# Two stage borders of a fused mixture-of-experts and attention kernel: gathers issued in the block before

## What was changed

Rows for the first four experts (eight indirect DMAs) are gathered at the end of dispatch's block, into tiles that both blocks share; VectorE makes the lists as soon as the list matmuls are done, ahead of the slots and weights of the tokens. The eight gathers of attention's first half stand at the end of the experts' block, after its output stores have landed. In the third block the first half's rows are then added tile by tile, each with its statistics; TensorE does 45 instead of 30 matmuls on zeros, from another point, and turns the first half tile by tile. The rest of the diff passes the shared tiles and semaphores along; the counts of one set of store semaphores, which is now taken from the gathers', rise by 32.

```diff
 
-def dispatch(nc, outer, tag, consts, routing, x, w, xn_d, base_d, home):
+def gather_rows(pool, routing, xn_d, handed, e):
+
+    for c in range(CH):
+        pool.indirect_dma_start(
+            out=handed.xg[e % handed.R][:, c, :], out_offset=None, in_=xn_d,
+            in_offset=bass.IndirectOffsetOnAxis(ap=routing["lists"][:, e, c:c + 1], axis=0),
+        ).then_inc(handed.rows_loaded[e % handed.R], 16)
+
+
+class Handed:
+
+
+    R, ROWS_AT = 4, 221152
+
+    def __init__(self, nc, signals, home):
+        size = 4 * CH * D
+        self.xg = [nc.alloc_sbuf_tensor_at(f"handed_xg{s}", [P, CH, D], fp32, offset=self.ROWS_AT + s * size) for s in range(self.R)]
+        self.rows_loaded = [signals.take(True, False) for s in range(self.R)]
+        self.ye = home.room[:, :, :].rearrange("p n a -> p (n a)")[:, 10240:12288].rearrange("p (t k d) -> p t k d", t=GT, k=2)
+        self.first_rows = [signals.take(True, False) for t in range(GT)]
+
+
+def dispatch(nc, outer, tag, consts, routing, x, w, xn_d, base_d, home, handed):
...
                     add_shared(g - 1)
             add_shared(GROUPS - 1)
+            for s in range(RN):
+                pool.wait_ge(xn_stored[s], 16 * len(range(s, GROUPS, RN)))
+            pool.wait_ge(list_step, 3)
+            for e in range(handed.R):
+                gather_rows(pool, routing, xn_d, handed, e)
 
...
                 dve.wait_ge(finished, steps)
 
+            dve.wait_ge(lists_added, GROUPS + 1)
+            dve.tensor_copy(list_parts[:, :, :, :], ps_list[:, :, :, :]).then_inc(list_step, 1)
+            dve.wait_ge(list_step, 1)
+            dve.scalar_tensor_tensor(list_f[:, :, :], list_parts[:, :, 1, :], float(P), list_parts[:, :, 0, :], ALU.mult, ALU.add).then_inc(list_step, 1)
+            dve.wait_ge(list_step, 2)
+            dve.tensor_copy(routing["lists"][:, :, :], list_f[:, :, :].rearrange("p c e -> p e c")).then_inc(list_step, 1)
+
...
 
-            dve.wait_ge(lists_added, GROUPS + 1)
-            step(dve.tensor_copy(list_parts[:, :, :, :], ps_list[:, :, :, :]))
-            step(dve.scalar_tensor_tensor(list_f[:, :, :], list_parts[:, :, 1, :], float(P), list_parts[:, :, 0, :], ALU.mult, ALU.add))
...
         w2 = [sb(f"w2_{s}", [P, D]) for s in range(R)]
-        xg = [sb(f"xg{s}", [P, CH, D]) for s in range(R)]
+        xg, rows_loaded = handed.xg, handed.rows_loaded
...
-        rows_loaded = [sem(f"rows_loaded{s}", gathers=True) for s in range(R)]
...
         @block.gpsimd
         def _(pool):
             outer.next_stage(pool)
-            for e in range(EXPERTS):
-                if e >= R:
-                    pool.wait_ge(turned, e - R + 1)
-                for c in range(CH):
+            for e in range(R, EXPERTS):
+                pool.wait_ge(turned, e - R + 1)
+                gather_rows(pool, routing, xn_d, handed, e)
+            pool.wait_ge(home.split, 6)
+            pool.wait_ge(zero_stored, 16)
+            for s in range(R):
+                pool.wait_ge(y_stored[s], 16 * (EXPERTS // R))
+            for t in range(GT):
+                for k in range(2):
                     pool.indirect_dma_start(
-                        out=xg[e % R][:, c, :], out_offset=None, in_=xn_d,
-                        in_offset=bass.IndirectOffsetOnAxis(ap=routing["lists"][:, e, c:c + 1], axis=0),
-                    ).then_inc(rows_loaded[e % R], 16)
+                        out=handed.ye[:, t, k, :], out_offset=None, in_=y_d,
+                        in_offset=bass.IndirectOffsetOnAxis(ap=routing["slots"][:, t, k:k + 1], axis=0),
+                    ).then_inc(handed.first_rows[t], 16)
 
         @block.scalar
...
             def gather(j):
-                if j:
-
-                    pool.wait_ge(added, 8 * j)
+                pool.wait_ge(added, 8 * j)
                 for t in range(GT):
                     for k in range(2):
...
 
-            gather(0)
...
                         turned_lo(j, TURN_N, n_t, 2 * (j + 1), n_hi, n_lo)
 
-            add_first(0)
-            add_second(0)
-            row_statistics(0)
+            def first_half_rows():
+                x1 = x1_of(0)
+                dve.wait_ge(base_loaded[0], 16)
+                for t in range(GT):
+                    dve.wait_ge(first_rows[t], 16 * 2)
+                    for k in range(2):
+                        if k:
+                            dve.wait_ge(added, 2 * t + 1)
+                        dve.scalar_tensor_tensor(x1[:, t, :], ye[:, t, k, :], routing["halves"][:, t, k:k + 1], x1[:, t, :], ALU.mult, ALU.add).then_inc(added, 1)
+                    dve.wait_ge(added, 2 * t + 2)
+                    dve.bn_stats(x_bn[:, t, :], x1[:, t, :]).then_inc(x_stats, 1)
+                    dve.wait_ge(x_stats, 2 * t + 1)
+                    dve.bn_aggr(x_mv[:, t, :], x_bn[:, t, :]).then_inc(x_stats, 1)
+                var = x_mv[:, :, 1]
+                dve.wait_ge(x_stats, 8)
+                dve.tensor_scalar(x_under[:, 0, :], var, LN_EPS, None, ALU.add).then_inc(x_ready, 1)
+                dve.tensor_scalar(x_under[:, 1, :], var, 1.0 + LN_EPS, LN_EPS * LN_EPS, ALU.mult, ALU.add).then_inc(x_ready, 1)
+
+            first_half_rows()
             dve.wait_ge(x_scales, 1)
             n_first(0)
...
                     t_tiles(0)
 
-            pe.wait_ge(x_ready, 2)
-            keep_turning(pe, acc[2][:, 0:D], consts["zeros"], 30)
-            pe.wait_ge(n_ready, 8)
-            turn(n_of(0), None, 0)
+            pe.wait_ge(x_stats, 4)
+            keep_turning(pe, acc[2][:, 0:D], consts["zeros"], 45)
+            for t in range(GT):
+                pe.wait_ge(n_ready, GT + t + 1)
+                for k in range(KD):
+                    last = pe.transpose(work[k][:, t * P:(t + 1) * P], n_of(0)[:, t, k * P:(k + 1) * P], consts["eye"][:, :])
+                    if t == GT - 1:
+                        last.then_inc(work_full[k], 1)
             for j in range(HALVES):
                 iteration(j)
...
```

More of the change, by code:

```diff
@@ L205, in dispatch @@
         down_ready, shared_copied, base_ready = sem("down_ready"), sem("shared_copied"), sem("base_ready")
-        exp_ready, gap_ready, finished = sem("exp_ready"), sem("gap_ready"), sem("finished")
+        exp_ready, gap_ready, finished, list_step = sem("exp_ready"), sem("gap_ready"), sem("finished"), sem("list_step")
         iota_e, iota_c = consts["iota_e"], consts["iota_c"]
@@ L491, in _ @@
             step(dve.tensor_tensor(routing["halves"][:, :, 1], routing["halves"][:, :, 0], gap_all[:, :], ALU.mult))
-            dve.wait_ge(lists_added, GROUPS + 1)
-            step(dve.tensor_copy(list_parts[:, :, :, :], ps_list[:, :, :, :]))
-            step(dve.scalar_tensor_tensor(list_f[:, :, :], list_parts[:, :, 1, :], float(P), list_parts[:, :, 0, :], ALU.mult, ALU.add))
-            step(dve.tensor_copy(routing["lists"][:, :, :], list_f[:, :, :].rearrange("p c e -> p e c")))
         @block.tensor
@@ L580, in _, with experts @@
             pe.matmul(ps_list_flat, zeros[:, 0:P], zeros[:, :], start=False, stop=True).then_inc(lists_added, 1)
-def experts(nc, outer, tag, consts, routing, w, xn_d, y_d, home=None):
+def experts(nc, outer, tag, consts, routing, w, xn_d, y_d, home, handed):
     R, F = 4, 2
@@ L830, in subtract, with attention_to_end @@
         dve.tensor_tensor(self.part(n, 1), self.room[:, n, :], self.part(n, 0).bitcast(fp32), ALU.subtract).then_inc(self.split, 1)
-def attention_to_end(nc, outer, tag, consts, routing, home, w, base_d, y_d, base1_d, xs_d, meta_d, y2_d, out):
+def attention_to_end(nc, outer, tag, consts, routing, home, handed, w, base_d, y_d, base1_d, xs_d, meta_d, y2_d, out):
     fr = mybir.dt.float32r
@@ L904, in attention_to_end @@
         x1 = room[:, 6144:10240].rearrange("p (j t d) -> p j t d", j=XR, t=GT)
-        ye = room[:, 10240:12288].rearrange("p (t k d) -> p t k d", t=GT, k=2)
+        ye, first_rows = handed.ye, handed.first_rows
         t_rows = sb("t_rows", [P, GT, D])
@@ L1002, in attention_to_end @@
         w13_loaded, e_w2_loaded = [sem(f"w13_loaded{s}", late=True) for s in range(WR)], [sem(f"e_w2_loaded{s}", late=True) for s in range(WR)]
-        slots_loaded, y_stored = [sem(f"slots_loaded{s}") for s in range(YR)], [sem(f"y_stored{s}", gathers=True) for s in range(YR)]
+        slots_loaded, y_stored = [sem(f"slots_loaded{s}") for s in range(YR)], first_rows
         who_loaded, slots_turned, xe_rounded, xe_split = sem("who_loaded"), sem("slots_turned"), sem("xe_rounded"), sem("xe_split")
@@ L1135, in _ @@
             for s in range(YR):
-                sp.wait_ge(y_stored[s], 16 * CH * (EXPERTS // YR))
+                sp.wait_ge(y_stored[s], 16 * 2 + 16 * CH * (EXPERTS // YR))
             for g in range(GROUPS):
@@ L1295, in _ @@
             for s in range(YR):
-                pool.wait_ge(y_stored[s], 16 * CH * (EXPERTS // YR))
+                pool.wait_ge(y_stored[s], 16 * 2 + 16 * CH * (EXPERTS // YR))
         @block.scalar
@@ L1410, in copy_y @@
```

(11 more changed lines are left out.)

## The program it belongs to

```python
x = x + 0.5 * ffn(layernorm(x))
x = x + attn(layernorm(x))
x = x + 0.5 * ffn(layernorm(x))

def ffn(h):                       # x_ = rmsnorm(h) * rms_w, flat (8192, 256)
    topk_w, topk_ids = top_k(softmax(x_ @ gate_w.T), 2)      # normalised to sum 1
    xb = rows of x_ at (expert, place)                       # (64, 256, 256)
    g, u = split(einsum('ech,ehf->ecf', xb, w13), 2)
    yb = einsum('eci,eih->ech', silu(g) * u, w2)
    moe = sum over the 2 choices of topk_w * yb[expert, place]
    return moe + silu(x_ @ sw_gate) * (x_ @ sw_up) @ sw_down + h

def attn(x):                      # per sequence of 1024
    n = ln(x)
    W1, W2 = mlp(n, h1), mlp(n, h2)                          # 256 -> 1024 -> 256
    t = einsum('bzs,bsm->bzm', tril(W1 @ W2.T), n)
    return x + mlp(ln(x + ln(gelu(t))), fm)
```

## Baseline

| what | value |
|---|---|
| time, median of 3 (lowest, highest) | 2130.17 us (2128.63, 2131.33) |
| the profiled execution's time, its span | 2129.07 us, 2127.3 us |
| granted TensorE clock, mean of the span | 0.971 |
| busy share: TensorE matmul, VectorE, ScalarE, GpSimd | 92%, 62%, 51%, 52% |
| TensorE's share of the chain that ended last | 67% |
| last list matmul of dispatch (L580), start and duration | 185.09 us, 0.27 us |
| dispatch's last GpSimd work (L294), start and duration | 183.94 us, 2.35 us |
| first work of the experts' block, a VectorE memset | 189.86 us |
| experts' first gather, its start | 190.89 us |
| experts' eighth gather (L653), start and duration | 199.90 us, 0.95 us |
| experts' first gate matmul (L759) | 200.79 us |
| experts from 210 to 300 us: TensorE busy, clock, DMA share, rate | 82.17 of 90 us, 0.98, 0.90, 289 GB/s |
| TensorE's waits from 205 to 404 us, for VectorE's weight parts (L709) | 15.9 us in 12 waits |
| last output copy of the experts (L682), start and duration | 404.05 us, 0.60 us |
| attention's first gather (L1155), its start | 408.08 us |
| zero matmuls ahead of the first turn (L74), 30, start and busy | 424.96 us, 5.88 us |

### Its profile

How to read it: one execution, slowest core, us unless ns; L and a number is a source line. 1 busy time by engine, 2 the same in 40 slices (tenths; PEclk the granted TensorE clock), 3 DMA queues, 4 the chain that set the end, 5 groups by cost and what they waited for, 6 DMA issues and landing times.

```text
span 2127.3 us, 32645 instructions
## 1 busy us (share of the span) xinstructions
PE 1967.1 (92%) x11134; PEld 1676.6 (79%) x11134; DVE 1315.1 (62%) x3471; ACT 1086.4 (51%) x1989; POOL 1102.6 (52%) x1251
## 2 busy tenths in 40 slices
PE   6996989599999999999999999999999974998987
PEld 4665888578888888888888888888888864898854
DVE  5996656455576576575575665665765543565477
ACT  6874666444445454454454454554544532565753
POOL 6876767353245545645645545555445236565500
PEclk9998999899999999999999999999999987899999
DMA  9434988791032021120220310110200202899778
GB/s 284 151 122 144 297 274 288 255 306 39 1 100 75 26 97 41 63 87 23 90 80 21 99 40 21 60 41 21 60 11 21 82 8 78 236 330 309 276 243 278
DMA packets 236407, 270.09 MB, mean 127 GB/s; under 512 B 25489, under 2 KB 186322, under 8 KB 236242
## 3 DMA queue, kind: packets, MB, share of 16 engines
q1 hardware_dynamic: 199122, 192.40, 28.4%
q0 software_dynamic: 28672, 67.22, 9.4%
q10 hardware_dynamic: 8448, 8.39, 1.2%
HBM read 150.35 MB, written 117.57 MB: 126 GB/s over the span
## 4 chain that ended last, share of the span: by engine, by line
PE 67%; DVE 6%; DMA 2%; ACT 2%; issue 2%; POOL 2%; SPq 0%; ACTq 0%; DVEq 0%; POOLq 0%
PE attention_ring L1944 22%; PE attention_acc L1974 15%; PE attention_acc L1964 8%; PE attention_acc L2164 2%; PE attention_work L2020 2%; DMA home_room<-slot_rows 2%; PE attention_work L2037 2%; PE attention_work L2057 2%; PE attention_work L2053 2%; PE attention_ring L2154 2%; PE attention_acc L2154 2%; PE attention_ring L2189 2%; DVE attention_hid_l L1673 2%; PE attention_ring L2141 1%; PE attention_work L1932 1%
## 5 line engine op out<-in xcount | busy, mean ns | idle before, releaser
L1673 DVE TENSOR_TENSOR attention_hid_l<-attention_gelu,attention_hid_h 128x512 fp32r<-128x512 f32 x384 | 289.2, 753 | 486.2 <-ACT attention_gelu L1316 319.5
L1313 ACT ACTIVATE attention_hid_h<-attention_ring,home_b 128x512 fp32r<-128x512 f32 x384 | 264.4, 688 | 537.3 <-PE attention_ring L1944 537.0
L1316 ACT ACTIVATE attention_gelu<-attention_ring,home_b 128x512 f32<-128x512 f32 x384 | 261.7, 681 | 0.0
L1944 PE MATMUL attention_ring<-attention_n_t_h,home_w_h 128*128 128x512 f32 x512 | 204.0, 398 | 1.6 <-DVE attention_n_t_l L1665 1.6
L1974 PE MATMUL attention_acc<-attention_hid_h,home_w_h 128*128 128x512 f32 x512 | 201.2, 393 | 3.0 <-DVE home_room L1690 1.3
L1944 PE MATMUL attention_ring<-attention_n_t_h,home_w_l 128*128 128x512 f32 x512 | 199.8, 390 | 0.0
L1974 PE MATMUL attention_acc<-attention_hid_l,home_w_h 128*128 128x512 f32 x512 | 199.6, 390 | 0.0
L1944 PE MATMUL attention_ring<-attention_n_t_l,home_w_h 128*128 128x512 f32 x512 | 199.5, 390 | 0.0
L1974 PE MATMUL attention_acc<-attention_hid_h,home_w_l 128*128 128x512 f32 x512 | 199.3, 389 | 0.0
L1155 POOL DMA_INDIRECT home_room<-expert_rows,routing_slots x128 | 135.7, 1060 | 95.2 <-issue 53.5
L1203 POOL DMA_INDIRECT slot_rows<-attention_xn,attention_slot_at x120 | 123.5, 1030 | 94.7 <-DVE attention_meta_at L1608 62.8
(11 more groups left out here) (284 smaller groups left out, 5250.5 us busy)
## 6 DMA issues: line engine op xcount, KB each, us to landing
experts_w<-in_L_ffn_w SPq DMA_DIRECT2D x64, 256.0 KB, 4.5
expert_rows<-experts_y SPq DMA_DIRECT2D x64, 256.0 KB, 3.6
slot_rows<-const_zeros SPq DMA_DIRECT2D x16, 1024.0 KB, 10.6
token_rows<-const_zeros SPq DMA_DIRECT2D x16, 1024.0 KB, 10.1
home_room<-in_L_ffn_w SPq DMA_DIRECT2D x64, 256.0 KB, 4.7
home_room<-slot_rows SPq DMA_DIRECT2D x64, 256.0 KB, 4.6
final_y_rows<-token_rows SPq DMA_DIRECT2D x32, 512.0 KB, 7.6
dispatch_x_in<-in_L_attn_x SPq DMA_DIRECT2D x16, 512.0 KB, 6.0
```

The costliest lines, as they stand in the source:

```text
L1313: act.activation(hid[n % PARTS][0][:, :], ring[n % RING][:, :], ACT.Gelu, bias=b1[:, m, c:c + 1])
L1316: act.activation(gelu[n % GELUS][:, :], ring[n % RING][:, :], ACT.Gelu, bias=b1[:, m, c:c + 1]).then_inc(ring_free, 1)
L1673: dve.tensor_tensor(hid[n % PARTS][1][:, :], gelu[n % GELUS][:, :], hid[n % PARTS][0][:, :].bitcast(fp32), ALU.subtract).then_inc(hid_read ...
L1944: last = pe.matmul(ring[n % RING][:, :], w1[m][wp][:, k, c * P:(c + 1) * P], rows_t[xp][:, k, :], start=(q == 0), stop=(q == 2 * len(TERMS ...
```

## Timing with the edit

The edit cost 0.52% of the run time.

The change makes the kernel slower: 2140.47 us median of 10 runs (2135.19 to 2145.73) against 2130.16 us (2124.05 to 2135.13) before. The ratio is 1.0052 with a 95% interval of 1.0038 to 1.0065. The profiled execution took 2143.67 us, 3.2 us over its median; its span is 2141.9 us.

What follows compares the result with a forecast made beforehand. TensorE was taken to bound most of the kernel, idling at the two borders where the change acts. Terms of +1.8 and +2.3 us sum to +4.1 us, possibly reduced by early rows: 2134.0 us predicted, range 2130.0 to 2138.5.

Steps and rivals of the forecast that it cites:

- The block closes as a whole, and the gathers hold it shut: Both borders: engines start the next block only when all have left this one; eight serial gathers take about 9.7 us.
- a time within 0.2% of before: Whole kernel: the case of a time within 0.2% of before, chance 0.49.
- The closing itself: First border: eighth gather ends near 196.8 us, weight loads start near 197.8 us; second border: shut until about 417 us.
- The gathers' start: End of dispatch: gathers can begin at about 186.7 us, after the last list matmul plus 1.2 us of VectorE work.
- The first gate matmul: First border: late weight loads move the experts' first gate matmul from 200.79 to about 202.6 us, +1.8 us.
- The experts' stage: Between the borders: no loss in the sum; a few early expert rows in flight may take something back.
- The rival: Experts' stage paced by DMA: weights' 7.7 us delay less 3.6 us, +4.1 at first border, 2136.6 us; clearly slower 0.43.
- The second border: Experts' end to attention's first product: late base rows and extra VectorE waits move it from 433.28 to about 435.6 us, +2.3.

## Afterwards

### Why the prediction was wrong

The main cause of the slowdown is that the eight gathers are issued one after the other ahead of a border which no engine passes until all are through. At the first border the experts' block opened 15.6 us after dispatch's last list matmul instead of 4.8 us, at the second attention's block opened 16.0 us after the last output copy instead of 3.2 us. With only two of the eight gathers left ahead of the first border (all else at that border as changed, attention as before) the kernel took 2129.15 us, 0.9999 of the kernel before; with all eight there it took 2135.99 us, +7.7 us. With two instead of eight ahead of the second border, and no gathers ahead of the first, the loss fell from 7.4 to 3.0 us.

Of the 14.6 us between the two traces, 10.5 us lie at the two borders (5.1 and 5.4 us up to the first product behind each). Another 4.4 us lie within the experts' stage, where they come with the late opening by a way that stays open.

- **"The block closes as a whole, and the gathers hold it shut": right.** This mechanism was forecast, and so was a slower kernel, though a time within 0.2% of before was held a little likelier. The forecast sum was +4.1 us (1.8 at the first border, 2.3 at the second), and +11.1 us (8.1 to 13.8) was measured. The steps that failed are the sizes of the terms below and the two terms that were put at nothing, the experts' stage and TensorE's clock.
- **The closing itself was mis-sized, in both terms.** About 1 us was reckoned from the end of the last issue to the next block. Measured were 2.5 us (196.51 to 199.04 us), 2.9 us at the second border (424.91 to 427.82 us), and 2.3 to 3.3 us in the other runs with gathers in front of a border. The rows landed a median 2.7 to 2.9 us after their issue had begun, so 1.8 to 2.0 us after it had ended, and it may be their landing that is waited for; no run tells that from another cost of closing. The Trainium skill (Perfetto Trace Analysis, section "DMA Instruction — SWDGE (GPSIMD)") says that the profile ends such an instruction when its descriptors are written, not when the data have moved. By that section the trace agrees, as the rows land after the 0.95 us of issue.
- **The gathers' start was put too early.** The first gather was reckoned to begin 1.6 us after the start of dispatch's last list matmul, with 1.2 us of VectorE work between. It began 3.1 us after it (183.47 to 186.55 us). VectorE's three steps took 1.8 us, one of them 1.12 us beside a GpSimd addition that ran until 185.21 us (the same step took 0.29 us in the kernel before, with GpSimd idle), and the gather followed 0.9 us after the list. The late start (1.5 us) and the slower closing (2.8 us up to the weights' request at 199.32 us, with 1.0 us reckoned) make up the 3.3 us between forecast and measurement at the first border.
- **The first gate matmul: +1.8 us was forecast, +5.1 us measured** (from 15.8 to 20.9 us after the last list matmul). The mechanism was right: in the kernel before, the rows set this moment, and the weights had slack; in the changed one the weights set it, asked for at 199.32 us and used at 204.32 us. TensorE in the kernel before:

```profile
197.84 1.12 PE L746 MATMUL experts_ps_t<-const_eye,experts_xg 128*128 128x128 f32 x4 [12.48 <-DMA experts_xg<-xn_rows,routing_affine]
...
200.86 0.56 PE L759 MATMUL experts_ps_gu<-experts_x_hi,experts_w_hi 128*128 128x256 f32 x1
```

  Asking for the weights 5.0 us later in the kernel before, with nothing else changed, cost nothing (2128.13 us, ratio 0.9996). The opening slipped 10.8 us, more than the slack.
- **The experts' stage was taken to run as before, or to win something from its early rows. It lost 4.4 us** between the first gate matmul and the last output copy (203.2 to 207.6 us). From the block's opening to the last output copy the stage took 212.8 to 215.1 us in all eight kernels, 214.2 us before and 212.8 us after: rows that were there early made it no shorter, and the 10.8 us by which it opened late came out as 9.4 us at its end. What ties its end to its opening is open; the weights' request is not it, as the run with late weights took 213.3 us. The loss comes in jumps. After expert 8's silu, ScalarE and VectorE split a large attention weight (1.9 and 2.3 us) and TensorE idles; in the changed kernel it idled 2.9 us instead of 2.0 us and its granted clock fell to half. Windows of the kernel after, two microseconds each (busy us of PE, PEld, DVE, ACT and POOL, then granted clock, DMA share, GB/s):

```profile
234.00:236.00 2.00, 0.09 (x1) 0.00 (x0) 1.42 (x2) 0.46 (x1) 1.69 (x2) 1.00 0.41 150
236.00:238.00 2.00, 1.05 (x5) 1.05 (x6) 1.66 (x3) 1.96 (x6) 1.70 (x2) 0.53 0.53 124
238.00:240.00 2.00, 2.00 (x10) 2.00 (x10) 0.82 (x2) 0.67 (x3) 0.14 (x1) 0.50 1.08 315
240.00:242.00 2.00, 2.00 (x7) 1.53 (x7) 0.42 (x1) 0.30 (x1) 0.00 (x0) 0.50 0.83 286
```

  And of the kernel before, around and behind its idle 2.0 us (230.3 to 232.3 us):

```profile
228.00:232.00 4.00, 2.29 (x16) 2.00 (x15) 3.23 (x3) 3.38 (x7) 3.57 (x2) 1.00 0.97 338
232.00:234.00 2.00, 1.69 (x13) 1.69 (x14) 1.79 (x4) 0.72 (x2) 1.51 (x2) 1.00 0.89 299
234.00:236.00 2.00, 2.00 (x16) 1.90 (x15) 0.42 (x1) 1.01 (x3) 1.00 (x2) 1.00 0.93 307
```

  From expert 8's to expert 12's silu it took 16.7 us in the changed kernel, 15.4 and 14.5 us in the two with only the first border's gathers early (eight and two of them), and 13.1 us in the five without early gathers there, the kernel before among them. Why this stall comes with the early gathers is not settled. Expert 10's weights were split 7.1 us after their request in the changed kernel and 7.0 us in the one with the first border's eight gathers, against 4.5 us before (224.60 to 229.10 us) and 5.1 to 6.2 us in the other five, but that is a sign and no test. The kernel with two early gathers was no slower in its median; its profiled execution, 2132.54 us, was its slowest of ten.
- **The rival, an experts' stage paced by DMA from its first weight request** (2136.6 us), named a time nearer to the result, but its mechanism falls by the same run with late weights: 5.0 us later, no loss, and the last output copy 218.7 us after the last list matmul as against 219.0.
- **The second border: +2.3 us was forecast, +5.4 us measured** to attention's first product. Attention's opening, from the last output copy: +12.8 us instead of the +10.8 reckoned. Base rows from request to use: 4.4 us instead of the 3.3 us reckoned. So VectorE's first add came 4.7 us later and not 1.6. Asking for them before the border, in a kernel with the second border's part alone, gave back 3.6 of 7.4 us. The tile-by-tile adds and statistics took 6.7 us (432.22 to 438.87 us) instead of 5.2 us, +1.4 us instead of +0.7. The later steps up to the product took 0.7 us less than before.
- **TensorE's clock behind the new turn was left out.** The turn is the transposes of the first half, now tile by tile. Here are 20 us of attention from its first product, before and after (columns as above):

```profile
433.28:453.28 20.00, 19.78 (x86) 16.05 (x87) 9.86 (x12) 10.15 (x16) 13.05 (x16) 1.00 1.05 310
```

```profile
446.51:466.51 20.00, 20.00 (x81) 16.38 (x82) 7.17 (x10) 9.24 (x15) 14.20 (x16) 0.91 1.05 314
```

  At half clock a matmul follows the last after 0.43 us instead of 0.23. In the four kernels with the new turn 77 to 81 matmuls ran in these 20 us, and 88 in the three others besides the kernel before, whose trace has 86. Seven fewer at 0.23 us are an estimated 1.6 us. From its first product to its end, attention took 1692.8 to 1697.3 us in the four and 1692.2 to 1694.0 us in the others, so the estimate fits most of them but not all. What TensorE did before it fell: 45 matmuls on zeros until 443.2 us, eight transposes from 443.06 us, then 2.08 us idle; in the kernel before, 30 on zeros until 430.8 us, the transposes, then 1.57 us idle, and the clock stayed at 1.00. The old turn was not put back alone, so this goes by association over eight traces.

### What to carry to other kernels

Before work is moved ahead of a barrier, ask what every other engine would start right behind it: an issue queue of eight gathers at 1.25 us each is overlap for its consumer and a 10 us stop for the loads of all others. Move only as much as the slack of the others' first loads covers, or move those loads with it: at the first border two gathers held the block 2.4 us longer, which no median showed, and at the second the early base rows gave back about half of the loss. Price a barrier behind asynchronous transfers from a trace that has such transfers in front of it: the first border closed 0.6 to 1.4 us after the last work without gathers, and 2.3 to 2.6 us after the last issue with them.

### What the runs showed of the hardware that was not expected

- **Loads in flight slow the one that is waited for.** With the weights held back, the first expert's rows were turned 4.3 us after the first gather's issue (190.33 to 194.63 us); with the weights in flight, 7.0 us (190.89 to 197.84 us). That is one trace of each. The early weight request of the kernel before bought nothing, as the late one cost nothing.
- **Waiting VectorE steps cost more.** Four adds that don't depend on each other start 0.40 us apart (419.66 to 421.25 us, for four), while two adds into the same tile, the second waiting for the first, take 1.04 us to the next step (432.22 to 433.26 us), 0.52 us each. The Trainium skill (VectorE: DVE Perf Modes, section "The DRAIN you can't avoid") reports eight copies with a semaphore after each as no slower than eight with one after the last. The four adds here each raise a semaphore and wait for none, and no run leaves their semaphores out. The steps that wait on their own predecessor are slower, and for them the measurement decides.
- **A VectorE step beside GpSimd arithmetic can take several times as long.** The same step on the list (128x128) took 1.12 us while a GpSimd addition ran, and 0.29 us when GpSimd was idle. In the kernel before, another step (128x64) started at 184.06 us and took 2.29 us, until GpSimd's addition ended at 186.29 us.
- **TensorE's clock makes a short stall longer.** Its two levels are 1.2 and 2.4 GHz. A stall of 2.9 us at 234 us was followed by 0.50 to 0.53 of the full clock for some 6 us, a stall of 2.0 us in the same place of the kernel before by none.
